# A maximum and a signal of its own for each PSUM bank of attention scores

## The edit

Each score matmul signals on its own, each maximum reads one bank of 512 columns and signals on its own, and each matmul waits for the maximum that last read its bank. The signals count four to a head in place of two, and the places that wait for a whole head or batch count accordingly.

```diff
--- before.py
+++ after.py
@@ -178,8 +178,8 @@
     gate_ready = signal("gate_ready", KV)
     split_link = signal("split_link", 7)
     dup_ready = signal("dup_ready", 2)
-    s_done = signal("s_done", 2 * H)
-    max_ready = signal("max_ready", 2 * H)
+    s_done = signal("s_done", H * TT)
+    max_ready = signal("max_ready", H * TT)
     mrow_in = signal("mrow_in", H, unit=16)
     st_done = signal("st_done", H * TT)
     exp_ready = signal("exp_ready", H * TT)
@@ -230,7 +230,7 @@
                 sp.sem_inc(passed, 1)
                 sp.wait_ge(st_done.sem, st_done.past(n, (h + 1) * TT))
                 sp.sem_inc(passed, 1)
-                sp.wait_ge(max_ready.sem, max_ready.at(n, 2 * h + 2))
+                sp.wait_ge(max_ready.sem, max_ready.at(n, (h + 1) * TT))
                 sp.dma_start(qT[SPLIT:SPLIT + 1, h, :].bitcast(F32).rearrange("o (p t) -> o p t", t=TT),
                              nmax[:, h:h + 1, :].bitcast(F32)).then_inc(mrow_in.sem, 16)
 
@@ -360,17 +360,17 @@
 
         def scores(n, p, h, half):
 
-            if h == 0 and half == 0:
-                pe.wait_ge(max_ready.sem, max_ready.past(n, 2 * H))
-            else:
-                pe.wait_ge(max_ready.sem, max_ready.at(n, 2 * h + half))
             if half == 0:
                 pe.wait_ge(head_read.sem, head_read.at(n, PIECE["turn", h] + 1))
             for t in range(2):
+                i = h * TT + 2 * half + t
+                if i < 2:
+                    pe.wait_ge(max_ready.sem, max_ready.past(n, H * TT - 1 + t))
+                else:
+                    pe.wait_ge(max_ready.sem, max_ready.at(n, i - 1))
                 queries = qT[0:SPLIT, h, :].rearrange("d (p t) -> d t p", t=TT)[:, 2 * half + t]
-                last = pe.matmul(ps[:, S_BANK + t, :], queries, kT[p][0:SPLIT, h // G, :],
-                                 start=True, stop=True)
-            last.then_inc(s_done.sem, 1)
+                pe.matmul(ps[:, S_BANK + t, :], queries, kT[p][0:SPLIT, h // G, :],
+                          start=True, stop=True).then_inc(s_done.sem, 1)
 
         def scores_t(n, p, h, *tiles):
 
@@ -524,7 +524,7 @@
             scores_t(n, p, 6, 3)
             scores_t(n, p, 7, 0, 1)
             scores_t(n, p, 7, 2, 3)
-            pe.wait_ge(max_ready.sem, max_ready.at(n, 2 * H))
+            pe.wait_ge(max_ready.sem, max_ready.at(n, H * TT))
             pe.wait_ge(outs_ready.sem, outs_ready.at(n, 1))
             advance(following_part)
             for t in range(TT - 1):
@@ -682,11 +682,13 @@
         dve.wait_ge(consts_set, SETS)
 
         def maxima(n, h, half):
-            dve.wait_ge(s_done.sem, s_done.at(n, 2 * h + half + 1))
             if half == 0:
                 dve.wait_ge(mrow_in.sem, mrow_in.past(n, h + 1))
-            dve.tensor_reduce(nmax[:, h, 2 * half:2 * half + 2], ps[:, S_BANK:S_BANK + 2, :], AX_X,
-                              ALU.max, negate=True).then_inc(max_ready.sem, 1)
+            for t in range(2):
+                i = 2 * half + t
+                dve.wait_ge(s_done.sem, s_done.at(n, h * TT + i + 1))
+                dve.tensor_reduce(nmax[:, h, i:i + 1], ps[:, S_BANK + t, :], AX_X,
+                                  ALU.max, negate=True).then_inc(max_ready.sem, 1)
 
         def rotate(n, p, split):
 
@@ -840,7 +842,7 @@
 
         over_batches(dve, head, batch, drain)
 
-    return Programs(sync, gpsimd, tensor, scalar, vector, {"scores_read": (max_ready.sem, max_ready.at(B - 1, 2 * H)),
+    return Programs(sync, gpsimd, tensor, scalar, vector, {"scores_read": (max_ready.sem, max_ready.at(B - 1, H * TT)),
                                                            "g0_weighted": (pv_done.sem, pv_done.at(B - 1, TT)),
                                                            "weighted": (pv_done.sem, pv_done.at(B - 1, KV * TT))})
```

## The computation

```python
q = _apply_partial_rope(q, cos, sin)
k = _apply_partial_rope(k, cos, sin)
qg4 = q.reshape(B, KV, G, S, D)
scores = jnp.einsum('bkgsd,bktd->bkgst', qg4, k) / jnp.sqrt(jnp.asarray(D, q.dtype))
attn = jax.nn.softmax(scores, axis=-1)
out = jnp.einsum('bkgst,bktd->bkgsd', attn, v)
out = out.reshape(B, H, S, D).transpose(0, 2, 1, 3).reshape(B, S, H * D)
out = out * jax.nn.silu(gate)
return out @ Wo
```

## The kernel as it stood

| what | before |
|---|---|
| time, median of 3 runs | 1192.46 us (1189.04 to 1193.66) |
| the profiled execution: its time, its span | 1193.87 us, 1192.1 us |
| busy in the span: TensorE, VectorE, ScalarE, GpSimd | 90%, 75%, 66%, 50% |
| busy from 170 to 220 us, in the global attention: TensorE, VectorE, ScalarE, GpSimd | 47.63, 35.52, 28.67, 5.69 of 50 us |
| granted TensorE clock from 170 to 220 us | 1.00 |

### Profiler output for the unedited kernel

One profiled execution on the slowest core, in us unless ns is written; L12 is line 12 of the kernel. 1 busy time (PEld: TensorE's weight loads), 2 busy tenths in 40 slices (PEclk: granted clock), 3 DMA queues, 4 the chain that ended last, 5 costly groups with the idle time before them and its releaser, 6 DMA issues.

```text
span 1192.1 us, 27955 instructions
## 1 busy us (share of the span) xinstructions
PE 1067.6 (90%) x8896; PEld 647.6 (54%) x8896; DVE 899.5 (75%) x1416; ACT 786.2 (66%) x2012; POOL 591.4 (50%) x541
## 2 busy tenths in 40 slices
PE   4799999999999996999999998996899999997995
PEld 3555454555545433666666665433566666666442
DVE  2557677676776547999999985655899999995785
ACT  2455565555655335999999985224899999996344
POOL 4001110111101137899999992115999999993222
PEclk8899999999999878999999999998999999998998
DMA  5000000000000001111111111001111111110001
GB/s 171 1 10 2 10 10 0 9 0 9 9 0 1 1 19 28 32 33 36 26 35 26 35 26 48 1 0 36 28 38 27 35 27 35 30 32 20 0 27 45
DMA packets 34418, 28.62 MB, mean 24 GB/s; under 512 B 13450, under 2 KB 24500, under 8 KB 34356
## 3 DMA queue, kind: packets, MB, share of 16 engines
q1 hardware_dynamic: 34356, 27.84, 9.6%
HBM read 8.82 MB, written 2.10 MB: 9 GB/s over the span
## 4 chain that ended last, share of the span: by engine, by line
PE 54%; issue 17%; DVE 15%; POOL 7%; ACT 4%; DMA 1%; DVEq 1%; POOLq 1%; SPq 0%; ACTq 0%
PE ps_a L371 6%; PE ps_b L1176 6%; PE ps_b L1324 5%; PE ps_a L392 5%; PE ps_a L395 4%; PE ps_a L382 4%; PE ps_b L1333 3%; PE ps_b L1246 3%; DVE b_ss L1511 3%; PE ps_a L358 3%; PE ps_b L1230 3%; PE ps_b L1271 3%; DVE a_nmax L688 3%; POOL b_qk L1111 3%; PE ps_a L349 2%
## 5 line engine op out<-in xcount | busy, mean ns | idle before, releaser
L1420 ACT ACTIVATE b_probs<-ps_b,b_bias,b_rn 128x128 f32<-128x128 f32 x512 | 226.7, 464 | 19.6 <-DVE b_bias L1525 19.6
L688 DVE TENSOR_REDUCE a_nmax<-ps_a 128x2 fp32r<-128x1024 f32 x128 | 155.2, 1212 | 108.4 <-PE ps_a L371 106.2
L575 ACT ACTIVATE a_probs<-ps_a 128x512 f32<-128x512 f32 x256 | 145.7, 600 | 121.4 <-PE ps_a L382 119.9
L1092 POOL TENSOR_TENSOR b_rn<-b_rn,b_mhalf 128x16 f32<-128x16 f32 x64 | 187.4, 2928 | 0.7 <-POOL b_rn L1087 0.7
L1537 DVE TENSOR_TENSOR b_probs<-b_probs,b_rden 128x512 f32<-128x512 f32 x128 | 146.1, 1181 | 2.2
L1176 PE MATMUL ps_b<-b_wqkv,b_hT 128*128 128x512 f32 x256 | 128.7, 627 | 5.4 <-DVE b_rs L1506 5.4
L1098 POOL TENSOR_TENSOR b_qk<-b_rc,b_rs 128x512 f32<-128x512 f32 x64 | 81.5, 1274 | 67.4 <-DVE b_rs L1506 66.4
L382 PE MATMUL ps_a<-a_qT,a_kT 97*128 97x512 f32 x256 | 110.1, 479 | 2.2 <-ACT a_probs L575 2.1
L371 PE MATMUL ps_a<-a_kT,a_qT 96*128 96x512 f32 x256 | 101.2, 478 | 10.7 <-DVE a_nmax L688 9.3
L1420 ACT ACTIVATION_READ_ACCUMULATOR b_probs<-ps_b,b_bias,b_rn 128x1 f32 x512 | 107.5, 210 | 0.0
L1104 POOL TENSOR_TENSOR b_qk<-b_rc,b_rs 128x512 f32<-128x512 f32 x64 | 107.1, 1673 | 0.0
(11 more groups left out here) (122 smaller groups left out, 2342.7 us busy)
## 6 DMA issues: line engine op xcount, KB each, us to landing
b_vmix<-b_v SPq DMA_DIRECT2D x128, 128.0 KB, 2.3
a_xstage<-in_x SPq DMA_DIRECT2D x8, 256.0 KB, 2.8
out_x<-xtok SPq DMA_DIRECT2D x8, 256.0 KB, 2.3
b_wqkv<-in_wqkv SPq DMA_DIRECT2D x2, 768.0 KB, 5.8
a_qT<-a_nmax SPq DMA_DIRECT2D x64, 2.0 KB, 1.9
c_w<-in_w SPq DMA_DIRECT2D x2, 341.0 KB
b_xpos<-in_xpos SPq DMA_DIRECT2D x1, 512.0 KB, 7.1
b_wo<-in_lwo SPq DMA_DIRECT2D x2, 256.0 KB, 5.9
```

The lines of the kernel that those rows point to most:

```text
L575: act.activation(probs[:, h // G, h % G, t, :], ps[:, ST_BANK + i % NST, :], ACT.Exp, scale=SM_SCALE).then_inc(exp_ready.sem, 1)
L688: dve.tensor_reduce(nmax[:, h, 2 * half:2 * half + 2], ps[:, S_BANK:S_BANK + 2, :], AX_X, ALU.max, negate=True).then_inc(max_ready.sem, 1)
L1092: pool.tensor_tensor(rn[:, t, :], rn[:, t, :], mhalf[:], ALU.pow).then_inc(rn_link.sem, 1)
L1420: act.activation(probs[:, t % 2, e, :], ps[:, S_BANK + r, a * P:(a + 1) * P], ACT.Exp, scale=rn[:, t, h:h + 1], bias=bias[:, t % 2, e:e + ...
```

## A guess before measuring

TensorE was taken to bound the global attention, busy 47.6 of 50 us, so only its losses around the score banks could be won. 24 stops at 0.3 us made 7 us less: 1185.5 us, range 1176 to 1196.

## On the chip

Run time went down by 0.72%.

With the change the kernel took 1183.91 us (median of 5 runs, 1182.42 to 1185.04), against 1192.46 us before (5 runs, 1189.04 to 1194.72). The ratio is 0.9928 with a 95% interval of 0.9907 to 0.9948: 0.5% to 0.9% faster. The profiled execution took 1182.97 us, with a span of 1180.3 us.

The account below looks back on a forecast made before the run.

Parts of the forecast that it names:

- What a stop becomes: At the score banks, first bank refilled beneath the second maximum: 2.14 us becomes about 1.9, plus up to 0.25 more saved.
- The sum, 24 stops at 0.3 us: Global attention: 24 times the maximum stopped TensorE before a score pair; 0.3 us won at each makes 7 us.
- the stops of the weight load: Score pairs: TensorE's weight load waited for the maximum 37 times, 23.4 us, most of it beneath other matmuls; no gain counted.
- VectorE's price: Split maxima on VectorE: 128 times 0.14 us added, 18 us, mostly in idle time.
- its way to a slower kernel: Around rotation and reciprocals VectorE sets the pace: 49 pairs hand on 0.14 us, about 1199 us; slower by over 0.5%: 0.13.
- The waits added to TensorE: Score matmuls each waiting for their own signal: free once met, as transposed scores run a pair in 0.47 us too.

Follow-up runs that it names:

- the early start alone: Changed kernel, edited: each maximum starts when its own bank's matmul ends, but TensorE refills a pair only when both maxima are read; 1189.37 us, ratio 0.9968.
- the split alone: Changed kernel, edited: two maxima instructions, but started when both matmuls have ended, and the pair refilled when both are read; 1193.72 us, ratio 1.0016.

## Looking back

### Why the prediction was right, and which term was not

The forecast was 1185.5 us, 7 us less than before; 8.5 us less was measured, in the range of 1176 to 1196 us. The main cause of the gain is that TensorE refills the first score bank while VectorE still reads the second. With this alone, and the maximum starting as late as before, one of the five steady batches in the middle of the attention took 48.76 us, against 49.48 before and 48.58 with the full change: 0.72 of the 0.90 us. With the earlier start alone it took 49.17 us. The whole times were 1182.28 us (ratio 0.9929, 0.9905 to 0.9953; the full change 0.9928) and 1189.37 us (ratio 0.9968).

**What a stop becomes: right.** The forecast put a stop, from the start of the maximum to the end of the refilled pair, at 2.14 us before and about 1.9 after. Timeline of the kernel after, the same place of a batch (start, us, instruction, what ended the idle time before it):

```profile
220.35 0.63 PE L372 MATMUL ps_a<-a_kT,a_qT 96*128 96x512 f32 x2
...
220.79 1.29 DVE L690 TENSOR_REDUCE a_nmax<-ps_a 128x1 fp32r<-128x512 f32 x2 [1.47 <-PE ps_a L372]
...
221.87 0.57 PEld L372 LDWEIGHTS ps_a<-a_kT,a_qT 96*128 96x128 f32 x2
221.90 0.86 PE L372 MATMUL ps_a<-a_kT,a_qT 96*128 96x512 f32 x2
```

And of the kernel before:

```profile
227.21 0.63 PE L371 MATMUL ps_a<-a_kT,a_qT 96*128 96x512 f32 x2
...
227.88 1.23 DVE L688 TENSOR_REDUCE a_nmax<-ps_a 128x2 fp32r<-128x1024 f32 x1 [1.44 <-PE ps_a L371]
...
229.16 0.87 PE L371 MATMUL ps_a<-a_kT,a_qT 96*128 96x512 f32 x2 [0.16 <-DVE a_nmax L688]
```

From the start of the maximum to the end of the pair is 1.97 us now (222.76 less 220.79), and was 2.15 in these rows. The maximum starts 0.44 us after its score pair, not 0.67. TensorE begins the refill at 221.90, before the second maximum ends at 222.08, and no longer idles. The chain of waits of after goes through this place in TensorE's own work alone, where before it went through a maximum of 1.24 us:

```profile
220.51 0.47 PE ps_a L372 x2
220.98 0.72 PE ps_a L382 x2
221.70 0.44 PE ps_a L358 x4
222.14 0.62 PE ps_a L372 x2
```

**The sum, 24 stops at 0.3 us: right in size, but only in part from these stops.** Only 11 of the 24 idle stops of TensorE, 3.2 us, lay in the five steady batches, two or three in each; the others lay in the parts ahead of them and behind. Waits in the five batches before (us in total, times, longest):

```profile
PE ps_a L371 <- DVE a_nmax L688: 3.2, 11, 0.4
```

In the steady batches they gave about 0.2 us each. In the batch that runs from output projection to output projection in 49.36 us before (from 213.16 us) and 48.36 after (from 206.76), a pair of scores starts so much later than the projection:

| pair (head, half) | before | after | TensorE ahead by |
|---|---|---|---|
| 7, first | 5.76 | 5.78 | -0.02 |
| 7, second | 8.89 | 8.66 | 0.23 |
| 0, first | 11.07 | 10.83 | 0.24 |
| 0, second | 14.05 | 13.59 | 0.46 |
| 1, first (idle before) | 16.00 | 15.14 | 0.86 |
| 1, second | 18.99 | 18.24 | 0.75 |
| 2, first | 21.23 | 20.49 | 0.74 |
| 2, second | 24.77 | 23.90 | 0.87 |
| 4, first | 35.90 | 35.02 | 0.88 |
| 4, second (idle before) | 38.39 | 36.98 | 1.41 |
| 5, first | 41.69 | 40.68 | 1.01 |

Past the two places where TensorE idled, 0.29 and 0.13 us are kept (0.75 less 0.46, 1.01 less 0.88); the other 0.58 of the 1.00 us come at the pairs of heads 7, 0 and 2, where it did not idle. This is one of three batches that gain 1.00 to 1.03 us; the two between them gain 0.73 us, about 0.5 of it at the two idle places. Over all five, read in the same way, about 2.5 of the 4.5 us are kept at the 11 places where TensorE idled, and 2.0 us elsewhere.

**The step that failed: the stops of the weight load were named, but given no price.** The forecast counted 37 times that only the weight load waited for the maximum, 23.4 us, called most of that hidden beneath other matmuls, and left it out of the sum. It was not all hidden: where the first weight load starts late, the pair itself is longer, and the page counts this as busy time. The first pair of head 0 shows it, before, with its weight load (PEld) held 0.21 us by the maximum, and after, where nothing holds it:

```profile
224.22 0.54 PEld L371 LDWEIGHTS ps_a<-a_kT,a_qT 96*128 96x128 f32 x2 [0.21 <-DVE a_nmax L688]
224.23 0.86 PE L371 MATMUL ps_a<-a_kT,a_qT 96*128 96x512 f32 x2
```

```profile
217.36 0.54 PEld L372 LDWEIGHTS ps_a<-a_kT,a_qT 96*128 96x128 f32 x2
217.59 0.64 PE L372 MATMUL ps_a<-a_kT,a_qT 96*128 96x512 f32 x2
```

That is 0.22 us for one pair; it stands so in three of the five batches, and the first pair of head 2 is 0.12 to 0.19 us shorter in all five. Over the five steady batches TensorE's idle time fell by 2.8 us (11.59 to 8.78 us) and its busy time by 1.7 us (235.81 to 234.13), for the same work at the same clock. The two halves of the change act on different sides: the refill alone brought idle time to 8.76 and busy time to 235.06 us, the early start alone to 11.47 and 234.40. The loss can't be read from one group of rows, though. The weight load's waits for the maximum came to 10.2 us before and 11.0 after, and the score pairs' own busy time to 61.54 and 62.01, since other pairs grew, as the next paragraph shows. The run with the old refill wait at just the two idle places of a batch fits: it lost 0.30 of the 0.90 us (48.88 us a batch).

**A pair that starts early can stop in its middle.** At the second pair of head 4, where 0.39 us of idle time stood before, TensorE starts 0.53 us more ahead and has 0.40 of that taken back by the next pair. The timeline of after shows the pair from 243.74 us:

```profile
243.00 1.28 DVE L690 TENSOR_REDUCE a_nmax<-ps_a 128x1 fp32r<-128x512 f32 x2
...
243.74 1.22 PE L372 MATMUL ps_a<-a_kT,a_qT 96*128 96x512 f32 x2
244.34 0.31 PEld L372 LDWEIGHTS ps_a<-a_kT,a_qT 96*128 96x128 f32 x1 [0.29 <-DVE a_nmax L690]
```

The second matmul's weights wait for the second maximum, so the pair takes 1.22 us and not 0.86. The maximum here starts as VectorE comes free from other work, not when the scores come, so the earlier signal gives nothing: 0.13 us is kept where 0.25 us was forecast for such a stop. The five batches agree (0.11 to 0.13 us).

**VectorE's price: too high.** The forecast charged 0.14 us for each split maximum, from the durations of single instructions, 18 us in all; its way to a slower kernel passed 0.14 us on at 49 pairs and ended at 1199 us, which did not come. Two back to back take 1.29 us against 1.23, and VectorE is busy 0.06 us a pair longer (7.7 us over 128). With the split alone the kernel took 1193.72 us beside 1193.16, ratio 1.0016 (1.0000 to 1.0033). The Trainium skill, Perfetto Trace Analysis, "Optimizing Scalar/DVE Operations", says that breaking up instructions may let work be completed sooner where ScalarE or VectorE isn't saturated but causes bubbles (idle time) on other engines. The trace agrees for the full change: VectorE was busy 35.5 of 50 us before, and TensorE's idle time behind the maximum fell from 9.3 to 1.1 us. The split without signals of its own won nothing.

**The waits added to TensorE: no cost seen.** A pair whose waits are met takes 0.47 us in the chain of after, as it did before. (The timeline gives such a pair 0.63 us, from a start that overlaps the matmul before it, so the 0.87 us of a stopped pair is to be set against 0.63 and not against 0.47.)

**That the number came so near is in part luck.** The part of the attention ahead of the steady batches ran at a granted clock of 0.94 both times and is 2.9 us shorter from its first maximum, with TensorE's idle time behind the maximum down from 4.1 to 0.6 us; with the 4.5 us of the steady batches that makes 7.4 us. The part behind them is 3.4 us shorter, but ran at 0.91 before and 0.97 after, and what the change and what the clock gave of this stays open. So does their share in the whole time: the three fastest of 23 runs of the kernel before (1187.21 to 1188.41 us) had a mean granted clock of 0.970 or 0.971 and the others 0.964 to 0.968, while all five of the changed kernel had 0.97. The forecast had no term for this.

### What to carry to other kernels

Where a producer refills several buffers that one long instruction reads, let each buffer be released by its own read: the refill beneath the second read paid most here, and it can pay even on an engine that the profile shows as busy 95% of the time. Count the wait of the weight load too, since a pair of matmuls whose first weights come late grows longer and is still told as busy (0.86 against 0.64 us here); read it from the timeline, since the sum of these waits did not fall (10.2 us before, 11.0 after). Judge a change of some tenths of a microsecond by the period of a steady stage, since parts of the program that it doesn't touch moved the whole time by more (they took from 766.7 to 773.6 us here).

### What was not expected of the hardware

The code after the attention is the same in all six kernels, but from the start of the last maximum to the end of the span the profiled executions took 772.8 us (before), 773.6 (the change), 773.4 (early start alone), 770.9 (old wait at two pairs), 769.0 (split alone) and 766.7 us (refill alone). The granted clock of the 20 us behind the last maximum goes with it roughly: 0.66, 0.66, 0.83, 0.83, 0.91 and 0.91, in the same order. Windows of these 20 us, for the changed kernel and for the one with the refill alone:

```profile
406.70:426.70 20.00, 19.09 (x80) 5.89 (x80) 8.66 (x10) 7.99 (x14) 6.50 (x10) 0.66 0.01 1
```

```profile
411.30:431.30 20.00, 18.78 (x102) 6.60 (x102) 10.22 (x12) 8.58 (x15) 9.54 (x11) 0.91 0.01 1
```

TensorE gets through 80 matmuls in the one and 102 in the other. In slices of 5 us the changed kernel's clock is 0.55, 0.50 and 0.59 from 406.7 us on, all near the lower level of 1.2 GHz, and then 1.00. With the refill alone one slice is at 0.66 and those around it at 1.00. In the 5 us before its fall TensorE was busy for 4.24 us in the first and 3.78 us in the second. With the refill alone the profiled execution is so 6.9 us shorter behind the last maximum than with the full change (766.7 against 773.6), which outweighs its stage, 3.0 us longer (31.2 to 411.3 us against 29.6 to 406.7). From the slices, the clock not granted comes to 6.8 us with the full change (5 us times 0.45, 0.50 and 0.41) and to 1.7 us with the refill alone (5 us times 0.34): an estimate of 5.1 of the 6.9 us, if TensorE sets the pace there. These are single executions, and what sets the length of this fall was not tried.
